# Early FFN tiles in the last pair, dequantization dealt 8, 8, 8, 3, pair 1's activations loaded in the prologue, and a changed order of tails in Wo and oT

**Profiler page.** The page is one execution under the profiler, slowest core; times in us unless marked ns, Lnnn a source line. Parts: engine busy times, 40 slices in busy tenths (PEclk is TensorE's granted clock), DMA queues, the critical chain, the costliest instruction groups (busy, mean ns, idle before and its releaser), DMA issues.

```text
span 589.6 us, 8428 instructions
## 1 busy us (share of the span) xinstructions
PE 551.1 (93%) x3113; PEld 478.4 (81%) x3113; DVE 359.2 (61%) x701; ACT 264.0 (45%) x708; POOL 136.0 (23%) x199
## 2 busy tenths in 40 slices
PE   7998689999989999999999997888899999999997
PEld 7888679988978988988879985666788887888885
DVE  4686299966499876599685699777234432311112
ACT  3664246754466663467744564635223221111110
POOL 1000346520355531365321456310000000000000
PEclk9998979999999999999999999889799999999999
DMA  8944966732957624947816966624333200300001
GB/s 238 266 185 179 373 227 217 263 107 86 328 197 250 233 82 152 324 163 235 257 54 202 358 200 219 194 86 139 111 108 107 63 14 0 143 0 1 0 1 71
DMA packets 38551, 94.87 MB, mean 161 GB/s; under 512 B 4393, under 2 KB 14651, under 8 KB 36079
## 3 DMA queue, kind: packets, MB, share of 16 engines
q1 hardware_dynamic: 32494, 53.83, 28.1%
q10 hardware_dynamic: 2160, 23.59, 11.1%
q0 software_dynamic: 3856, 16.91, 8.3%
HBM read 75.32 MB, written 19.07 MB: 160 GB/s over the span
## 4 chain that ended last, share of the span: by engine, by line
PE 75%; DVE 13%; DMA 7%; ACT 3%; issue 1%; SPq 0%; DVEq 0%
PE ps_ring L1028 16%; PE ps_scores L1011 10%; PE ps_ring L1011 10%; PE ps_ring L1130 9%; PE ps_ring L1117 7%; PE ps_pt L1169 5%; PE ps_scores L1097 5%; PE ps_ring L1169 5%; DMA xin<-in_x_dram 5%; PE ps_pt L1105 3%; DVE pT L904 2%; DVE oT L879 1%; DMA xin<-in_ctx_dram 1%; PE ps_ring L1066 1%; PE ps_ring L1068 1%
## 5 line engine op out<-in xcount | busy, mean ns | idle before, releaser
L505 POOL TENSOR_SCALAR probs<-probs,rsums 128x256 f32<-128x256 f32 x128 | 59.7, 480 | 129.4 <-DVE rsums L870 76.7
L1028 PE MATMUL ps_ring<-hT,wqT 128*128 128x256 f32 x576 | 78.2, 289 | 1.7 <-DVE wqT L731 1.7
L1028 PEld LDWEIGHTS ps_ring<-hT,wqT 128*128 128x128 f32 x576 | 73.4, 194 | 3.4 <-DVE wqT L731 2.1
L1117 PE MATMUL ps_ring<-pT,v_sb 128*96 128x512 f32 x192 | 53.6, 417 | 23.4 <-DVE pT L904 23.4
L1130 PE MATMUL ps_ring<-woT,oT 128*128 128x512 f32 x288 | 74.3, 404 | 0.0
L1130 PEld LDWEIGHTS ps_ring<-woT,oT 128*128 128x128 f32 x288 | 55.9, 197 | 12.8
L628 ACT ACTIVATE probs<-ps_scores,negmax 128x256 f32<-128x256 f32 x128 | 58.4, 468 | 11.3 <-DVE negmax L865 11.3
L1011 PE MATMUL ps_scores<-x2T,wgu 128*128 128x512 f32 (+1 forms) x264 | 62.4, 391 | 0.0
L1011 PE MATMUL ps_ring<-x2T,wgu 128*128 128x512 f32 (+1 forms) x264 | 61.7, 389 | 0.0
L526 POOL TENSOR_TENSOR dq_q<-dq_q,dq_t 128x688 f32<-128x688 f32 (+2 forms) x27 | 41.0, 1519 | 86.1 <-DVE dq_q L797 86.1
L1117 PEld LDWEIGHTS ps_ring<-pT,v_sb 128*96 128x96 f32 x192 | 30.7, 169 | 36.4 <-issue 20.1
(11 more groups left out here) (111 smaller groups left out, 932.9 us busy)
## 6 DMA issues: line engine op xcount, KB each, us to landing
woT<-wo_scratch ACTq DMA_DIRECT2D x15, 1536.0 KB, 7.7
wo_scratch<-woT SPq DMA_DIRECT2D x4, 1536.0 KB, 6.8
wgu_scratch<-dq_q SPq DMA_DIRECT2D x16, 344.0 KB, 2.5
st_gu<-wgu_scratch SPq DMA_DIRECT2D x20, 256.0 KB, 3.8
wo_raw<-in_L_xattn_Wo_dram SPq DMA_DIRECT2D x1, 3072.0 KB, 19.8
dq_q<-_L_ffn_gate_qweight_dram SPq DMA_DIRECT2D x8, 344.0 KB, 4.4
dq_q<-in_L_ffn_up_qweight_dram SPq DMA_DIRECT2D x8, 344.0 KB, 3.8
dq_q<-_L_ffn_down_qweight_dram SPq DMA_DIRECT2D x10, 256.0 KB, 3.4
```

The lines of the kernel that those rows point to most:

```text
L505: op = nc.gpsimd.tensor_scalar(probs[:, u % 2, h], probs[:, u % 2, h], rsums[:, u % 2, h:h + 1], 1.0, ALU.mult, ALU.mult)
L1028: op = nc.tensor.matmul(dst, stationary(a, c), moving(b, c), start=(c == 0 and n == 0), stop=(c == DC - 1 and n == len(PASSES) - 1))
L1117: op = nc.tensor.matmul(bank[0:HD], v_sb[:, pa, block_, kv * HD:(kv + 1) * HD], pT[:, pb, t], start=(t == 0 and n == 0), stop=(t == 1 and ...
```

**Timings so far.**

| | us |
|---|---|
| median of 3 runs (588.7 to 590.68) | 588.77 |
| the profiled execution, its own time | 591.46 |
| its span | 589.6 |
| TensorE (PE) busy | 551.1 (93%) |
| VectorE (DVE) busy | 359.2 (61%) |
| ScalarE (ACT) busy | 264.0 (45%) |
| GpSimd (POOL) busy | 136.0 (23%) |

**Task.**

```python
x = x + tanh(g_xattn) * attention(layernorm(x), ctx)      # x, ctx: (8, 128, 512) f32
x = x + tanh(g_ffn)   * ffn(layernorm(x))

# attention: 16 heads of 96, 4 key/value heads; the keys are ctx and layernorm(x), 256 in all
out = softmax((q @ k.T) * 96**-0.5) @ v;  return out @ Wo.T

# ffn: 512 -> 1376 -> 512, weights in 4 bits
W = (w4 - (z4[g_idx] + 1)) * scales[g_idx]                # gate, up, down
return (silu(x @ Wg) * (x @ Wu)) @ Wd
```

**Modification.** The filler: in the last pair gate and up of FFN tiles 0 and 1 (`g0 u0 g1 u1`) are computed in banks of the ring, copied out by ScalarE, and finished by `h` (silu and product), `w` (split of the down tile) and `m` (split of the hidden tile); `G` and `U` are now tile 2. The dequantization blocks are numbered through, gate and up first, and dealt 8, 8, 8, 3; the three of the last pair stand among `V1` to `V3`. The loads of x and ctx for pair 1 are issued in the prologue after `H3`, and `z`, `Z` (the small work on group indices) stand earlier. In Wo and oT the third chunk of a head group takes its tail from the head's own neighbouring columns (`TAIL_OF`), so that one transpose serves where two were needed. x2T is two tiles, one for each half of the tokens.

```diff
+TAIL_OF = (1, 2, 0)
 PRO_STEPS = """
-    k0 H0 H1 H2 H3 k1 K0 k2 K1 q0 K2 q1 Q0.0 q2 Q0.1 v0 Q0.2 v1 v2 q3 q4 q5 Q1.0
-    q6 q7 Q1.1 q8 q9 q10 q11 o6 o7 o8 o9 o10 o11 Q1.2 z S8 E8 R8 o0 o1 o2 Z S9 o3 o4 o5 E9""".split()
+    k0 H0 H1 H2 H3 k1 K0 k2 K1 q0 K2 q1 Q0.0 q2 Q0.1 v0 Q0.2 v1 v2 q3 q4 q5 z Q1.0
+    q6 q7 Z Q1.1 q8 q9 q10 q11 o6 o7 o8 o9 o10 o11 Q1.2 S8 E8 R8 o0 o1 o2 S9 o3 o4 o5 E9""".split()
 PAIR_STEPS = """
-    V0 V1 R1 V2 V3 L
-    P0 Q2.0 S2 D0 O0 A E2 R2 Q2.1
+    V0 V1 R1 V2 D0 V3 L
+    P0 Q2.0 S2 D1 O0 A E2 R2 Q2.1
...
 LAST_STEPS = """
-    V0 V1 R1 V2 V3
-    P0 Q2.0 S2 D0 O0 E2 R2 Q2.1
-    P1 Q2.2 S3 D1 O1 E3 Y0 R3 N0
-    P2 Q3.0 Q3.1 S4 D2 O2 E4 Y1 R4 T0
-    P3 Q3.2 S5 D3 O3 E5 Y2 R5 N1
-    P4 S6 D4 O4 E6 Y3 R6 T1 N2
-    P5 S7 O5 E7 R7 Y4 X0 X1 D5 T2
-    P6 W0 X2 X3 O6 Y5 P7 G W1 O7 Y6 U X4 X5 Y7""".split()
+    V0 V1 R1 D0 V2 D1 V3 D2
+    P0 Q2.0 S2 O0 E2 R2 Q2.1 N0
+    P1 Q2.2 S3 O1 E3 Y0 R3 N1 T0
+    P2 Q3.0 Q3.1 Q3.2 S4 O2 E4 Y1 R4 T1
+    P3 X0 X1 S5 O3 E5 Y2 R5 X2 X3 W0
+    P4 S6 g0 O4 E6 Y3 R6 W1
+    P5 S7 u0 O5 E7 Y4 R7 N2
+    P6 g1 O6 Y5 W2 T2 P7 u1 h0 O7 w0 m0 Y6 X4 G h1 w1 X5 Y7 U m1 W3""".split()
+GU_EARLY = 2
...
+BLOCKS_IN = (8, 8, 8, 3)
...
+def quant_block(g):
+    if g < 4 * DC:
+        return (("gate", "up")[g // 2 % 2], g % 2, g // 4, P)
+    t = g - 4 * DC
+    return ("down", 0, t, P if t < NT - 1 else LAST_N)
...
 # SyncE, prologue: the tables and Wo come first now, then
+            sp.wait_ge(ring_full, pro.done("H3"))
+            load_next(0)
             sp.wait_ge(z_chain, 2)
...
+            raw_block(0)
+            raw_block(1)
+            for kv, stored in ((2, wo_stored[0]), (3, wo_stored[1]), (0, wo_there[0]), (1, wo_there[1])):
+                store_wo(kv, stored)
...
 # SyncE, each pair
                 if last:
                     ...
+                    load_gu(0)
+                    load_gu(1)
+                elif i > 0:
                     sp.wait_ge(ring_full, ring.first)
+                    load_next(i)
+                for g in range(FIRST_BLOCK[i], FIRST_BLOCK[i] + BLOCKS_IN[i]):
+                    store_block(g)
+                    if g + 2 < BLOCKS:
+                        raw_block(g + 2)
...
 # TensorE, transposes of Wo
+                            if j == QT - 1:
+                                at = (kv * GROUP + j) * HD
+                                op = nc.tensor.transpose(bank[:, b * P:(b + 1) * P], wo_raw[:, b, at:at + P], ident[:])
+                                continue
+                            at = (kv * GROUP + QT) * HD + TAIL_OF[j] * TAIL - HD
...
 # TensorE, the filler
+                    elif step[0] in "gu":
+                        bank = open_slot(step)
+                        pe.wait_ge(ring_free, ring.done("X3"))
+                        pe.wait_ge(gu_low, int(step[1]) + 1)
+                        gate_or_up_product(bank, 0, int(step[1]), int(step[0] == "u")).then_inc(ring_full, 1)
                     elif step in ("G", "U"):
-                        gate_or_up(0, 0, int(step == "U"))
+                        gate_or_up(0, GU_EARLY, int(step == "U"))
...
+            down_tile(0, 0)
+            down_tile(0, 1)
+            for m in range(EARLY, BATCH):
+                transpose_x(m)
+            down_tile(0, GU_EARLY)
+            for at in range(GU_EARLY + 1, 2 * NT):
+                for mat in range(2):
+                    gate_or_up(at // NT, at % NT, mat)
+                if at > GU_EARLY + 1:
+                    down_tile((at - 1) // NT, (at - 1) % NT)
             down_tile(1, NT - 1)
```

More of the change, by code:

```diff
@@ L99, in ring_jobs @@
 def ring_jobs(steps):
-    return [s for s in steps if s[0] in "VQHKOYXkvqo"]
+    return [s for s in steps if s[0] in "VQHKOYXkvqogu"]
 def split_jobs(steps):
-    return [s for s in ring_jobs(steps) if s[0] != "Y"]
+    return [s for s in ring_jobs(steps) if s[0] not in "Ygu"]
 ATT_JOBS = sum(len(ring_jobs(steps_of(i))) for i in range(-1, PAIRS))
@@ L143, in last_on @@
     return max(n + 1 for n in range(ATT_JOBS) if n % RING in banks)
[L146 to L158, removed]
+BLOCKS_IN = (8, 8, 8, 3)
+FIRST_BLOCK = tuple(sum(BLOCKS_IN[:i]) for i in range(PAIRS))
+BLOCKS = sum(BLOCKS_IN)
+def quant_block(g):
[3 more added lines that the diff above has]
+    return ("down", 0, t, P if t < NT - 1 else LAST_N)
 ZROWS = GATE_GROUPS * ZB
@@ L243, in build, with gu_tiles @@
         ffn = ExitStack()
-        wgu_tiles = [sbuf(ffn, f"wgu{n}", [P, 2, 2, DC, P], F32R) for n in range(7)]
+        def gu_tiles(first, past):
+            return [sbuf(ffn, f"wgu{n}", [P, 2, 2, DC, P], F32R) for n in range(first, past)]
+        x2T = [sbuf(ffn, "x2T0", [P, 2, DC, 4 * TOK], F32R)]
+        wgu_tiles = gu_tiles(0, 4)
+        wgu10 = sbuf(ffn, "wgu10", [P, 2, 2, DC, P], F32R)
         res_b = sbuf(ffn, "res_b", [P, 2, D])
@@ L249, in build @@
         st_d = sbuf(ffn, "st_d", [P, 2, D])
-        wgu_tiles.append(sbuf(ffn, "wgu7", [P, 2, 2, DC, P], F32R))
+        wgu_tiles += gu_tiles(4, 5)
         res_a = sbuf(ffn, "res_a", [P, 2, D])
         st_gu = sbuf(ffn, "st_gu", [P, 2, 2, DC, P])
-        x2T = sbuf(ffn, "x2T", [P, 2, DC, BATCH * TOK], F32R)
+        x2T.append(sbuf(ffn, "x2T1", [P, 2, DC, 4 * TOK], F32R))
+        wgu_tiles += gu_tiles(5, 7)
         wd = sbuf(ffn, "wd", [P, NT, 2, D], F32R)
-        wgu_tiles += [sbuf(ffn, f"wgu{n}", [P, 2, 2, DC, P], F32R) for n in range(8, NT)]
+        wgu_tiles += gu_tiles(7, 10) + [wgu10]
         res = [res_a[:, 0], res_a[:, 1], res_b[:, 0], res_b[:, 1]]
@@ L315, in x_bank, with x2T_cols @@
         def x_bank(m):
[L317 removed]
+            return ps_ring[:, tail_ring.bank(f"X{m}") if m < EARLY else m - EARLY]
+        def x2T_cols(m, part):
+            return x2T[m // 4][:, part, :, m % 4 * P:(m % 4 + 1) * P]
         def in_rows(src, i):
@@ L367, in _, with store_wo, load_next @@
             sp.dma_start(table_d[:, 0, :], down[1]).then_inc(table_out, 16)
-            store_wo(2, wo_stored[0])
-            store_wo(3, wo_stored[1])
+            sp.dma_start(wo_raw[:], Wo.rearrange("(b p) e -> p b e", p=P)).then_inc(wo_in, 16)
+            sp.dma_start(xres[:], in_rows(x, 0)).then_inc(xres_in, 16)
+            pro = Ring(-1)
+            def store_wo(kv, done):
+                sp.wait_ge(ring_free, pro.done(f"o{kv * QT + QT - 1}"))
+                sp.dma_start(wo_scratch[kv], woT[kv % 2][:].bitcast(F32)).then_inc(done, 16)
+            def load_next(i):
+                sp.dma_start(xin[:, 0:2, :], in_rows(x, i + 1)).then_inc(x_in, 16)
+                sp.dma_start(xin[:, 2:4, :], in_rows(ctx, i + 1)).then_inc(ctx_in, 16)
+            sp.wait_ge(ring_full, pro.done("H3"))
+            load_next(0)
             sp.wait_ge(z_chain, 2)
@@ L413, in load_d, with body @@
                 sp.dma_start(st_d[0:w, n % 2], wd_scratch[n * P:n * P + w]).then_inc(stage_d_in[n % 2], 16)
-            def body(i, last):
+            def body(i):
                 ring = Ring(i)
-                blocks = len(dequant_blocks(i, last))
+                last = i == PAIRS - 1
                 if last:
@@ L421, in body @@
                         sp.dma_start(x1n[:, 2 * k:2 * k + 2], x1_scratch[2 * k:2 * k + 2].rearrange("m p d -> p m d")).then_inc(x1_in[k], 16)
-                if not last:
+                    load_gu(0)
+                    load_gu(1)
+                elif i > 0:
                     sp.wait_ge(ring_full, ring.first)
[L425 to L434, removed]
+                    load_next(i)
[3 more added lines that the diff above has]
+                        raw_block(g + 2)
                 if last:
-                    sp.wait_ge(w_out, 16 * (BLOCKS_PER_PAIR * PAIRS - 1))
+                    sp.wait_ge(w_out, 16 * BLOCKS)
                     sp.wait_ge(ring_full, ring.done("Q3.2"))
@@ L440, in body @@
                     load_gu(2)
+                    load_gu(3)
                 for b in range(2):
                     sp.wait_ge(ring_free, ring.done(f"Y{UNITS - 2 + b}"))
-                    sp.dma_start(x1_scratch[bass.ds(i * 2 + b, 1)].rearrange("b p d -> (b p) d"), xres[:, b]).then_inc(x1_out, 16)
+                    sp.dma_start(x1_scratch[i * 2 + b], xres[:, b]).then_inc(x1_out, 16)
                 if not last:
-                    sp.wait_ge(w_out, i * (BLOCKS_PER_PAIR * 16) + BLOCKS_PER_PAIR * 16)
-                    raw_block(i + 1, False, 0)
-                    raw_block(i + 1, False, 1)
                     sp.wait_ge(x1_out, i * 32 + 32)
                     sp.dma_start(xres[:], in_rows(x, i + 1)).then_inc(xres_in, 16)
-            for i in range(PAIRS - 1):
-                body(i, False)
-            body(PAIRS - 1, True)
+            for i in range(PAIRS):
+                body(i)
             def load_res(hf):
@@ L461, in _ @@
             sp.wait_ge(x1_out, PAIRS * 32)
+            sp.wait_ge(h_done, GU_EARLY)
             load_res(0)
[L463 to L466, removed]
+            for n in range(GU_EARLY, NT):
```

(208 more changed lines are left out.)

100 lines of the change are left out of this document (32 added, 68 removed).

**Outcome.** The edit cost 1.8% of the run time.

The changed kernel takes 599.93 us (median of 4 runs, 596.72 to 604.36) against 589.72 us of the kernel before on the same chip: the ratio is 1.0178, with an interval of 1.0109 to 1.0248. It is slower, by 1.8%.

The account below looks back on a forecast made before the run. TensorE, busy for 551 of 589.6 us, was taken as the bound, so only idle time, low clock and removed work could be won: 8 + 3 + 6 + 5 - 2 = 20 us, so 569 us, range 559 to 580.

Parts of the forecast that it names:

- the cost side of the sum: Pairs 0 to 2 unpack one block more each (1.45 us of VectorE); D0, D1, D2 together ahead of P0: about 2 us lost.
- the strongest way to the other side: Last pair: third block waits for first's store, VectorE stands some 15 us ahead of P0; about 593 us; slower 0.04.
- The cause given there: Last pair: the first block's store waits behind 2.5 MB of x1n and gate/up loads on the same queue.
- The eighth block in pairs 0 to 2: Each of these pairs unpacks one block more, 1.45 us of VectorE at 80% load; part of the about 2 us lost.
- The filler, 6 us: Last pair, 355 to 392 us: g0, u0, g1, u1 occupy TensorE and hold the clock; VectorE becomes the limit; 6 us won.
- the first down tiles, 5 us: Last pair: two down tiles instead of a wait cover the 3.9 us and its slow restart; 5 us won.
- The early load of pair 1's activations, 8 us: Pair 0: load moved ahead of the Wo stores removes VectorE's 7.44 us stand and O0's slow restart; about 8 us back.
- The prologue, 3 us: Prologue: z moved up can take the 1.9 us wait, and 16 of 96 Wo transposes go; 3 us together.
- The clock: Last pair, 355 to 392 us: granted clock 0.86; the filler can hold it. In the slower case TensorE idles at half clock.

**Why the prediction was wrong.**

The prediction was 569 us; the kernel took 599.93. The main cause of the measured outcome is the place of the last pair's dequantization blocks among VectorE's steps: three blocks in a row ahead of the step that transposes the first unit's probabilities (P0), at the moment when the pair's own transfers fill the DMA engines. VectorE, in order, stood 12.1 us for the second block's gather of scales and zeros and 4.8 us for the third block's packed weights, and TensorE 15.8 us for VectorE. With the second and third block moved behind the P steps of the next two units, and nothing else changed, the kernel took 583.8 us against 589.2 of the kernel before (ratio 0.992), and that wait was gone.

- **The step that failed** was the cost side of the sum: three blocks together ahead of P0 in the last pair, with an eighth block in each of the other pairs, were put at "about 2 us". It priced blocks by VectorE's busy time, 1.45 us each. What they cost is the way to them: a block needs a gather, which is issued only one block ahead, and its buffer needs the store of the block two before it. In place of the 2 us the stretch of the three blocks lost 15.8 us, and the other pairs 5.7. The forecast itself named the wait for the store as the strongest way to the other side, with 15 us ahead of P0 and 593 us in all, and gave slower a chance of 4%. That was right in place and near in size, and should have been the main case: the kernel before already had the DMA engines full (share 0.97) in the 12 us between the V steps and the first product with v (O) of its last pair, with no block waited for there.
- **The cause given there was half right.** It was 2.5 MB of loads ahead on SyncE's queue. With the gate/up loads (1 MB) moved behind the blocks, the wait fell from 15.8 to 10.8 us only. The store's 11.6 us fits the queue, but the longer stand was for the gather, which is on GpSimd's queue and was issued only when VectorE already needed it. That it took 11.6 us, and not its median of 6.5, while the DMA engines were full is put down to the sharing of these engines; the run with 1 MB less in the stretch, where it took 8.6 us, bears this out, but no run took the other loads away.
- **The eighth block in pairs 0 to 2** was part of the same 2 us. From the first O of pair 0 to the V steps of the last pair the changed kernel took 248.7 us in place of 243.0. With only the last pair's blocks moved this stretch, whose code is the same, took 251.2 us, so single traces differ by 2.5 us here. With the blocks of these pairs one unit later as well, and the eighth late in the pair, it took 245.7 us, and the kernel 577.2 (ratio 0.982). Again the place cost more than the work.
- **The filler, 6 us, and the first down tiles, 5 us: the total was right, its parts were not.** From the last pair's first O to the end the kernel took 247.9 us in place of 258.0; 10.1 measured, 11 forecast. By the traces the down tiles gave 2.6 us: the wait of 3.9 us at the first of them and its slow restart, 6.5 us together, are gone, but a wait of 2.2 us and a slow restart, 3.9 us together, stand at the third. The other 7.5 us fall to the filler's part. VectorE did not become the limit there, as the forecast had it: up to the end of the second down tile and the last transposes TensorE was busy for 78.0 of 82.3 us, VectorE for 61.0. Nor do the blocks that left explain it, for with two of the three back in this stretch it took 247.3 us. No run takes the filler out alone.
- **The early load of pair 1's activations, 8 us: right as a wait, wrong as a sum.** Alone it brought 2.4 us (586.8 us, ratio 0.996), since the store of a part of Wo, 12.2 us from issue to landing, then came last. With the small work and the tables earlier too, and no block ahead of P0, the first O of pair 0 came at 69.8 us in place of 76.5: 6.7 of the 8. Which of the earlier transfers freed the rest was not tested apart. In the change as made a block ahead of P0 gave part of it back (73.8).
- **The prologue, 3 us: not seen.** The wait for the small work moved with it and kept its 1.9 us. P0 of pair 0 came at 67.3 us in place of 65.1; four other runs with the same prologue had 64.6 to 66.0, so about zero is the fair reading. The 16 transposes did go: in one of these runs, with the clock as before (0.97), TensorE was busy for 55.3 us up to P0 in place of 57.6. Its waits grew by as much, which the forecast left out.
- **The clock** went the expected way, at the other end: in the wait the granted clock fell from full to 0.50, the lower of its levels, 1.2 GHz, and the six matmuls behind it took 2.85 us where 1.55 is usual. The Trainium skill, "TensorE: Matmul & The Clock Gate", section "HAM oscillation — how this bites in real kernels", describes waits for transfers after which the next matmuls run at the slow clock; the trace agrees, with that pair of numbers.

**What to carry to other kernels.**

In lists that every engine follows in order, a step is not priced by its busy time but by when its inputs land: give a transfer time between its issue and its use, and put work with transfers of its own behind the step that the busiest engine waits for, and out of the stretch in which the stage's own loads run. When a sum holds a cheap step and the strongest objection is about that same step, compare the two with the rows at hand before giving the objection a small chance. Moving such a step needs a look at all in-order queues: the same block at the end of the pair kept VectorE free and held up the next activations on the queue that issues the loads, for 9.1 us in one pair and 11.6 in the next.

**What the runs showed of the hardware.**

A store of 256 KB took 11.6 us from issue to landing, where 344 KB stores of the same kernel have a median of 4.2, and a gather of one block 11.6 us, where the kernel's gathers have a median of 6.5, with the DMA engines at 0.96 to 1.10 of their time; 1 MB of loads less in that stretch took the two stands behind them from 16.9 to 11.9 us.
